# Routing a mixture of experts block by block, with an index list in place of copied rows

## The edit

The logits of a block are turned into choices, weights and positions inside the cross stage, while later blocks are computed; logits and counts share a bank with the scores. Each expert has a fixed region of 33 tiles in a list; a token's entry there is 16 bytes (weight, destination row, source row, and 1 for the first of its two experts). The list is filled with blanks in the context stage. The routing stage, the buffer `xs` and its clearing are gone. The expert stage loads a tile's entries, gathers the rows of `x2` by index, and adds the row itself to the first of the two outputs. The final stage adds the two outputs and normalises on ScalarE. The expert weights not loaded early are loaded during the last block, over buffers of the cross stage. Loops of the expert and final stages are written out. The core of the diff:

```diff
 def context_stage
+            nc.gpsimd.memset(blank[:], 0.0).then_inc(blank_set, 1)
...
+            sp.wait_ge(blank_set, 3)
+            sp.dma_start(s["list"].rearrange("(p n) c -> p n c", p=P), blank[:]).then_inc(stored, 16)
 def cross_stage, SyncE
-            def store_logits(n):
-                sp.wait_ge(lg_sb, n + 1)
-                sp.dma_start(lg_v[n], lg[:]).then_inc(lg_out, 16)
+                if n == BLOCKS - 1:
+                    sp.wait_ge(ss_done, BLOCKS)
+                    load_experts_late(sp, a, s)
+                    sp.wait_ge(sc_done, 3 * TILE_N)
+                    load_experts_last(sp, a, s)
             store_x2(BLOCKS - 1)
 cross_stage, GpSimd
+            def listed_rows(m, tiles):
+                pool.wait_ge(placed, m + 1)
+                for t in tiles:
+                    for k in R:
+                        nc.gpsimd.indirect_dma_start(
+                            out=s["list"], out_offset=bass.IndirectOffsetOnAxis(ap=idx[:, k, t:t + 1], axis=0),
+                            in_=ent[:, t, k, :], in_offset=None).then_inc(list_out, 16)
...
+            for n in range(BLOCKS):
+                for t in T:
+                    g = n * BLK + t
+                    normed(g)
+                    if g + 1 < TILE_N:
+                        add_mask(g + 1)
+                    if n >= 2 and t in (1, 2):
+                        listed_rows(n - 2, (2 * t - 2, 2 * t - 1))
+            for m in (BLOCKS - 2, BLOCKS - 1):
+                listed_rows(m, T)
+            pool.wait_ge(list_out, 16 * BLOCKS * BLK * 2)
 cross_stage, TensorE (scores(g, rider) runs the rider before the last bank of scores is handed on)
+            def counts(n, to):
+                pe.wait_ge(picked, n + 1)
+                flat = pick[:].rearrange("p t e -> p (t e)")
+                pe.matmul(to[:, 0:BLK * NE], con[:, C_LT:C_LT + P], flat, start=True, stop=True)
+                return pe.matmul(to[:, BLK * NE:2 * BLK * NE], con[:, C_ONE:C_ONE + P], flat, start=True, stop=True)
...
-                        scores(g + 2)
+                        if t == 2 and n:
+                            rider = lambda to, m=n - 1: logits(m, to)
+                        if t == 0 and n >= 2:
+                            rider = lambda to, m=n - 2: counts(m, to)
+                        scores(g + 2, rider)
 cross_stage, ScalarE
-                    if n == 1 and t == 1:
-                        for k in R:
-                            act.dma_start(s["xs"].rearrange("(m k) p d -> k p m d", k=2)[k],
-                                          empty[k][:].unsqueeze(1).broadcast_to([P, (FT + 1) // 2, ROW])
-                                          ).then_inc(zero_out, 16)
+                    if t == 3 and n:
+                        weights_exp(n - 1)
 cross_stage, VectorE (link: the next step waits for this one)
+            def shifted_logits(m):
+                link(V.tensor_reduce(row[:], lg[:], AX_X, ALU.max))
+                V.tensor_tensor(pr[:], lg[:], ex(row[:]), ALU.subtract).then_inc(shifted, 1)
+            def top_two(m):
+                dve.wait_ge(exped, m + 1)
...
+                V.tensor_scalar(pick[:], pick[:], 1.5, None, ALU.is_lt).then_inc(picked, 1)
...
+            def entries(m):
+                dve.wait_ge(counted, m + 1)
+                link(V.tensor_copy(cum[:, 0], cum[:, BLK]))
+                for t in T:
+                    link(V.tensor_tensor(cum[:, t + 1], cum[:, t], cnt[:, 1, t], ALU.add))
...
+                V.tensor_scalar(ent[:, :, :, 1:3], ids[:, :, :, 1:3], float(m * BT), None, ALU.add).then_inc(placed, 1)
+            def tile_list():
+                link(V.tensor_tensor(ct[:], cum[:, BLK], con[:, C_REG:C_REG + NE], ALU.subtract))
...
+                V.tensor_copy(s["tile_r"][:], skip[:]).then_inc(listed, 1)
+                V.tensor_copy(s["tile_e"][:], off[:]).then_inc(listed, 1)
...
+                    if t == 2 and n:
+                        shifted_logits(n - 1)
                     if t == 3 and n:
-                        logits_out(n - 1)
+                        top_two(n - 1)
+                    if t == 0 and n >= 2:
+                        entries(n - 2)
-def route_stage(nc, a, s):
...
 def expert_stage
+            for j in range(FT):                         # SyncE
+                q = j % 8
+                if j >= 8:
+                    sp.wait_ge(o_done, j - 7)
+                r = sp.value_load(tile_r[0:1, j:j + 1], min_val=0, max_val=NE * REGION - 1)
+                sp.dma_start(rows[q][:], lists[bass.ds(r, 1)].rearrange("n p c -> (n p) c")).then_inc(rows_in[q], 16)
-                sp.dma_start(xs[q][:], s["xs"][j][:, 0:D]).then_inc(xs_in[q], 16)
+            def gather(j):                              # GpSimd
+                q = j % 4
+                pool.wait_ge(idx_done, j + 1)
+                if j >= 4:
+                    pool.wait_ge(xT_done, j - 3)
+                    pool.wait_ge(kept_done, j - 3)
+                nc.gpsimd.indirect_dma_start(
+                    out=xs[q][:], out_offset=None, in_=s["x2"].rearrange("t p d -> (t p) d"),
+                    in_offset=bass.IndirectOffsetOnAxis(ap=idx[j % 8][:, 1:2], axis=0)).then_inc(xs_in[q], 16)
+            def scatter(j):
+                q = j % 4
+                pool.wait_ge(o_done, j + 1)
+                if j:
+                    pool.wait_ge(o_out[(j - 1) % 4], 16 * ((j - 1) // 4) + 16)
...
+            for j in range(ROW_LEAD):                   # ROW_LEAD = 2
+                gather(j)
+            for j in range(FT + 2):
+                if j + ROW_LEAD < FT:
+                    gather(j + ROW_LEAD)
+                if j >= 2:
+                    scatter(j - 2)
+                nc.scalar.activation(kept[j % 4][:], xs[j % 4][:], ACT.Copy, scale=rows[j % 8][:, 3:4]
+                                     ).then_inc(kept_done, 1)
-                nc.vector.tensor_scalar(o[q][:], o[q][:], end[q][:, 0:1], None, ALU.mult).then_inc(o_done[q], 1)
+                nc.vector.scalar_tensor_tensor(o[r][:], o[r][:], rows[j % 8][:, 0:1], kept[r][:], ALU.mult, ALU.add
+                                               ).then_inc(o_done, 1)
 def final_stage
+                    last = nc.scalar.activation(z[n][:, t, :], z[n][:, t, :], ACT.Identity, bias=shift[n][:, t:t + 1],
+                                                scale=rstd[n][:, t:t + 1])
-                    last = nc.vector.tensor_scalar(z[q][:, t, :], z[q][:, t, :], mv[q][:, t, 0:1],
-                                                rstd[q][:, t:t + 1], ALU.subtract, ALU.mult)
-                    nc.vector.tensor_tensor(z[q][:], z[q][:], x2[:, bass.ds(i * BLK * len(R) + q * BLK, BLK), :], ALU.add
-                                            ).then_inc(a_done[q], 1)
```

More of the change, by code:

```diff
@@ L1437, in cross_stage @@
         lg = sb("lg4", [P, BLK, NE])
+        pr = sb("pr4", [P, BLK, NE])
+        pick = sb("pick4", [P, BLK, NE])
+        wt = sb("wt4", [P, BLK, NE])
+        pos = sb("pos4", [P, BLK, NE])
+        cmp1, cmp2 = sb("cmp1_4", [P, BLK, NE, NE]), sb("cmp2_4", [P, BLK, NE, NE])
+        row = sb("row4", [P, BLK])
+        cnt = sb("cnt4", [P, 2, BLK, NE])
+        cum = sb("cum4", [P, BLK + 1, NE])
+        posf = sb("posf4", [P, 2, BLK])
+        idx = ctx.enter_context(nc.sbuf_tensor("idx4", [P, 2, BLK], I32))
+        ent = sb("ent4", [P, BLK, 2, ENT])
+        ids = sb("ids4", [P, BLK, 2, ENT])
+        k128 = sb("k128_4", [P, TILES])
+        many = sb("many4", [P, NE, TILES])
+        nt = sb("nt4", [P, NE])
+        ct = sb("ct4", [P, NE])
+        of = sb("of4", [P, FT, NE])
+        off = sb("off4", [P, FT])
+        skip = sb("skip4", [P, FT])
         stats = sb("stats4", [P, BLK, 6])
@@ L1596, in scores @@
                                        kT[b % 2][:, j].rearrange("p r c -> p (r c)"), start=True, stop=True)
+                    if k == 2 and rider:
+                        mm = rider(S[2][:, RIDE:RIDE + 2 * BLK * NE])
                     mm.then_inc(sc_done, 1)
@@ L1632, in x2_turned, with logits @@
                 mm.then_inc(x2T_done, 1)
-            def logits(n):
+            def logits(n, to):
                 pe.wait_ge(x2T_sb, n * 2 + 2)
@@ L1687, in _ @@
                         queries(m, jobs[2])
-                    if t == 3 and n:
-                        logits(n - 1)
+                    if t == 2 and n == BLOCKS - 1:
+                        logits(n - 1, X).then_inc(lg_done, 1)
+            pe.wait_ge(lg_sb, BLOCKS - 1)
+            counts(BLOCKS - 2, X).then_inc(cn_done, 1)
             for k in R:
                 x2_turned(BLOCKS - 1, k)
-            logits(BLOCKS - 1)
+            logits(BLOCKS - 1, X).then_inc(lg_done, 1)
+            pe.wait_ge(lg_sb, BLOCKS)
+            counts(BLOCKS - 1, X).then_inc(cn_done, 1)
         @block.scalar
@@ L1800, in _, with link, logits_out @@
                 x2_out_of_psum(BLOCKS - 1, k)
+            weights_exp(BLOCKS - 1)
         @block.vector
```

(236 more changed lines are left out.)

537 lines of the change are left out of this document (185 added, 352 removed).

## The program it belongs to

```python
x = _layernorm(x + _L0_xattn_ref(x, ctx_1024, _lenS2, ...))     # 16 heads of 64, 77 keys
x = _layernorm(x + _L0_ffn_ref(x, ...))

def _L0_ffn_ref(x, router_w, gate_w, gate_b, up_w, up_b, down_w, down_b):
    xf = x.reshape(b * s, d)                                    # 4096 x 256
    probs = jax.nn.softmax(xf @ router_w.T, axis=-1)            # 8 experts
    topv, topi = jax.lax.top_k(probs, 2)
    mask = jnp.zeros_like(probs).at[jnp.arange(n)[:, None], topi].set(1.0)
    probs = probs * mask
    probs = probs / (probs.sum(axis=-1, keepdims=True) + 1e-09)
    g = jnp.einsum('nd,edf->nef', xf, gate_w) + gate_b          # 256 -> 512
    u = jnp.einsum('nd,edf->nef', xf, up_w) + up_b
    h = jax.nn.silu(g) * u
    expert_out = jnp.einsum('nef,efd->ned', h, down_w) + down_b # 512 -> 256
    return jnp.einsum('ne,ned->nd', probs, expert_out)
```

## Baseline

| | before |
|---|---|
| median of 3 runs | 2104.84 us (2102.48 to 2108.71) |
| profiled execution, time | 2092.43 us |
| profiled execution, span | 2090.6 us |
| TensorE matmul busy | 1695.1 us (81%) |
| VectorE busy | 1111.5 us (53%) |
| ScalarE busy | 825.1 us (39%) |
| GpSimd busy | 543.5 us (26%) |
| last store of logits issued | 1473.59 us |
| first matmul of the expert stage | 1602.19 us |
| last scatter of the expert stage issued | 2023.75 us |

### Profiler output for the unedited kernel

One profiled execution on the slowest core, in us unless ns is written; L12 is line 12 of the kernel. 1 busy time (PEld: TensorE's weight loads), 2 busy tenths in 40 slices (PEclk: granted clock), 3 DMA queues, 4 the chain that ended last, 5 costly groups with the idle time before them and its releaser, 6 DMA issues. The chain is left out here.

```text
span 2090.6 us, 42789 instructions
## 1 busy us (share of the span) xinstructions
PE 1695.1 (81%) x15943; PEld 1250.2 (60%) x15944; DVE 1111.5 (53%) x2357; ACT 825.1 (39%) x1765; POOL 543.5 (26%) x554
## 2 busy tenths in 40 slices
PE   6989847999999999857698999997103999999960
PEld 3444426989988998734366777776101666666640
DVE  4999965565565556424154555555511444444438
ACT  4777742444344434424344555553001222222210
POOL 0222216230323030010043333333073222222220
PEclk9999977999999999978899999998556999999985
DMA  2323244232233221123407623000765111111126
GB/s 84 128 83 130 91 126 145 69 89 72 65 89 89 60 77 48 37 80 134 144 4 192 169 71 108 32 21 21 244 203 165 46 45 45 45 44 46 44 73 197
DMA packets 154861, 191.13 MB, mean 91 GB/s; under 512 B 34631, under 2 KB 116091, under 8 KB 154587
## 3 DMA queue, kind: packets, MB, share of 16 engines
q1 hardware_dynamic: 120395, 139.66, 21.5%
q10 hardware_dynamic: 24032, 27.34, 4.5%
q0 software_dynamic: 10288, 22.04, 3.1%
HBM read 115.72 MB, written 73.27 MB: 90 GB/s over the span
## 5 line engine op out<-in xcount | busy, mean ns | idle before, releaser
L2253 ACT ACTIVATE xsT<-pX 128x256 f32<-128x256 f32 x72 | 27.6, 383 | 422.1 <-PE pX L2194 422.1
L517 DVE SCALAR_TENSOR_TENSOR conv_y<-conv_in,taps,conv_y 128x512 f32<-128x512 f32 x192 | 165.2, 875 | 19.2 <-ACT conv_y L388 14.6
L2170 POOL DMA_INDIRECT y<-o,idx x71 | 71.4, 1006 | 312.2 <-DVE o L2312 312.2
L1616 PE MATMUL xO<-vw,aT 128*128 128x256 f32 (+1 forms) x640 | 146.2, 385 | 1.1 <-ACT aT L1731 1.1
L2290 DVE TENSOR_TENSOR g<-pG,b_gu 128x512 f32<-128x512 f32 x71 | 49.1, 692 | 166.8 <-PE pU L2209 166.8
L2209 PE MATMUL pG<-w_gu,xsT 128*128 x284 | 135.6, 601 | 1.3 <-ACT xsT L2253 1.1
L1616 PEld LDWEIGHTS xO<-vw,aT 128*128 128x128 f32 (+1 forms) x640 | 122.7, 194 | 23.2 <-issue 6.2
L1537 POOL TENSOR_TENSOR sc<-sc,den 128x1232 f32<-128x1232 f32 x32 | 71.9, 2248 | 245.9 <-DVE den L1841 245.9
L2226 PE MATMUL pD<-w_d,hT 128*128 x568 | 134.2, 380 | 0.0
L1564 PE MATMUL xQ<-x1T,xw_q 128*128 128x512 f32 x256 | 126.4, 617 | 8.9 <-ACT qT L1703 6.2
L2209 PE MATMUL pU<-w_gu,xsT 128*128 x284 | 133.5, 593 | 0.0
(11 more groups left out here) (289 smaller groups left out, 3830.2 us busy)
## 6 DMA issues: line engine op xcount, KB each, us to landing
qkvg<-tok SPq DMA_DIRECT2D x8, 2048.0 KB, 6.6
xs<-empty ACTq DMA_DIRECT2D x2, 4644.0 KB, 31.6
xs<-xs SPq DMA_DIRECT2D x72, 128.0 KB, 2.0
qkvg<-gate SPq DMA_DIRECT2D x8, 1024.0 KB, 8.8
step<-step SPq DMA_DIRECT2D x32, 256.0 KB, 4.6
qk<-qkvg SPq DMA_DIRECT2D x32, 256.0 KB, 5.5
vb<-qkvg SPq DMA_DIRECT2D x32, 256.0 KB, 4.7
gt<-qkvg SPq DMA_DIRECT2D x32, 256.0 KB, 2.6
```

Source lines behind the costliest of these rows:

```text
L517: y = nc.vector.scalar_tensor_tensor(conv_y[m % 4][:], conv_in[b][:, m, k:k + BT], taps[:, m, k:k + 1], conv_y[m % 4][:], ALU.mult, ALU.add)
L1616: mm = pe.matmul(O[:, (g % 2) * D:(g % 2 + 1) * D], aT[g % 2][0:rows(c), c, :], vw[b % 2][0:rows(c), c, :], start=c == 0, stop=c == KCH - 1)
L2170: nc.gpsimd.indirect_dma_start(out=s["y"].rearrange("t p d -> (t p) d"), out_offset=bass.IndirectOffsetOnAxis(ap=idx[q][:], axis=0), in_=o ...
```

## Measured

Change in run time: -5.2%.

The kernel after takes 1995.15 us (median of 4 runs, 1993.81 to 1996.04) against 2104.74 us before: a ratio of 0.9477, 95% interval 0.946 to 0.9493, or 109.6 us. The profiled executions, 2092.43 and 1993.81 us, have spans of 2090.6 and 1992.0 us, 98.6 us apart. The profiled execution of before was faster than all ten timed ones of the later experiments (2097.09 to 2110.48 us), so the traces can show only 98.6 of the 109.6 us.

| stretch (us) | before | after | difference |
|---|---|---|---|
| start to the first division of the cross stage | 1046.3 | 1047.2 | +0.9 |
| first to last of its 32 divisions | 401.3 | 413.2 | +11.9 |
| last division to the first transposition of the expert stage | 154.6 | 56.8 | -97.8 |
| from there to the first load of the final stage | 428.0 | 430.8 | +2.8 |
| final stage | 60.4 | 44.1 | -16.3 |

A forecast was written before the change was run, and what follows sets the result against it. The prediction took TensorE to bound the cross stage (busy 98.3 of 100 us) and the expert stage, with TensorE idle 128.8 us between them. Its terms: 2104.8 - 98 + 6 - 11 = 2002 us, range 1980 to 2032.

The forecast's parts named there:

- 98 us for this: Between last logits and first expert-stage matmul: the 128.8 us TensorE gap shrinks to 30 us, saving about 98 us.
- What remains of the gap: After the last logits: VectorE steps 10 us, eight entry writes with landing 12, load-to-transpose chain 8; 30 us in all.
- most of some 9 us of VectorE steps per block fits into its waits: Cross stage: softmax chain needs 10.84 us per tile, TensorE gives about 12.5, so most routing steps of seven blocks fit.
- plus 6 us in all: Cross stage: TensorE counts and steps delaying a maximum cost about 1 us per block net of dropped 9 MB clearing.
- The expert stage at 5.9 us per tile: Expert stage: stays bound by TensorE at about 5.9 us per tile, the gather issued two tiles ahead and hidden.
- The strongest rival: Expert stage: gather waits behind an earlier scatter, 7.5 us per tile, 71 tiles lose 114 us, near 2116 us; slower 0.03.
- The final stage, minus 11 us: Final stage: VectorE loses residual addition (9.8 us) and normalisation (11.0 us), but transfers of 12 MB then limit: minus 11 us.

## Looking back

### Why the prediction was nearly right, and the step that failed

**The main cause.** The kernel before copied rows through 64 indirect writes of GpSimd, 1.27 us apart, in a routing stage of its own, while TensorE did nothing for 128.8 us between the last logits and the first transposition of the expert stage. After, 56 of the 64 writes and the routing of all blocks but the last run while the other engines work on the cross stage, and the gap is 33.7 us. The prediction said 98 us for this; the traces show 95.1: the writes there take 70.6 us less, the routing ahead of the first write 27.4 us less (9.0 us instead of 36.5), and what follows the last write 2.9 us more. With all 64 small writes put back at the end, and only a buffer per block added for them, the kernel took 2064.2 us instead of 1995.2: 69 of the 109.6 us are the hidden writes alone. That the entries are 16 bytes rather than a row of 1,032 makes no write cheaper.

**What remains of the gap** was forecast as 30 us. The last block's VectorE steps took 8.8 us (10 forecast). The eight writes with their landing and the end of the stage took 19.7 us (12 forecast): after the last write had left GpSimd, 9.0 us passed until the first load of the expert stage, where a landing of 2 to 3 us had been assumed; no run takes these 9.0 us apart. The chain of list load, index, gather and transposition took 5.0 us (8 forecast).

**The step that failed: "most of some 9 us of VectorE steps per block fits into its waits", with a net cost of about 1 us per block and plus 6 us in all.** The last logits came 10.1 us later (1483.45 us against 1473.37). From the first to the last of GpSimd's divisions in the softmax the cross stage became 11.9 us longer, and that is the sum of two larger terms. The issuing of the 9 MB of clearing on ScalarE had cost 12.0 us: with it issued by SyncE the kernel before took 389.3 us between these points instead of 401.3. From there to the 413.2 us of after are 23.9 us, which the routing inside the stage costs if dropping the clearing gains no more than moving it (no run drops it alone; the seventh division after the first comes 87.7 us after it in both traces). Leaving out the 14 steps that choose experts and weights in five blocks takes 16.0 us of that away, 3.2 us per block, or an estimated 19.2 for the six blocks that are chosen in this stretch. The 48 writes there cost nothing: without them the stretch took 412.8 us. The entry steps and the counts have what is left, under 5 us by this sum, and no run takes that apart. The forecast counted spare time over all tiles of a block; but the choosing steps of a block all meet one tile, and they don't fit there, for two reasons. They stand between one tile's sum and the next tile's maximum, where VectorE has some 3.5 us free (from 1256.8 to 1260.2 us in one block) and they take over 4 by themselves. And a step that reads two operands in SBUF waited for GpSimd's division or mask addition, which run in just this place: a comparison took 2.74 us instead of 0.42. With sums over one operand in their place, as long by themselves, 10.8 of the 16.0 us were gone in the traces and 16.6 of 17.7 in the medians, so that the waits are two thirds of the cost or more.

**The expert stage at 5.9 us per tile** came as forecast: 421.6 us before and 423.5 us after from the first transposition to the last scatter, 5.94 and 5.96 us for each of 71 tiles. The strongest rival, a gather that lets a tile take 7.5 us, did not come about.

**The final stage, minus 11 us,** fits the trace in its mechanism and was too small in size: 60.4 us became 44.1, minus 16.3. VectorE lost the residual and the normalisation, and it now waits 18.6 us for loads, as forecast; about 12.6 MB in 44 us are quicker than had been assumed. This is read from the traces alone; no run changes this stage by itself.

**The sum** came to 2002 us against 1995.15 measured, and part of that closeness is luck. In the traces the gap gave 3 us less and the cross stage cost 4 us more than forecast, while the final stage gave 5 us more; the forecast terms make 103 us where the traces show 98.6 and the medians 109.6. The other 11 us are in no trace: the profiled execution of before took 2092.43 us, and the median is 2104.74. With the clearing moved to SyncE the median of the kernel before fell by 14.5 us and its profiled execution by 4.3: 12.0 us were gained in the cross stage and 7.8 lost to longer row writes. Waits between row writes, if other executions of before have them too, are thus one place where the 11 us may lie; this is not shown, and stays open.

### What to carry to other kernels

The row of indirect writes cost here by the number of writes, not by their bytes (1.27 us each for rows of 1,032 bytes, 1.28 for entries of 16): either make fewer of them or let another engine's work run beside them. Before small steps are put into the waits of a busy engine, look at which wait it is: steps that stand between a sum and the next maximum of the loop delay the loop, and steps with two operands in SBUF also waited for GpSimd's arithmetic at the same moment. A change that removes a transfer may gain from the engine that issued it, so look at the issuing queue as well as at the bandwidth.

### What the runs showed of the hardware

A VectorE step with two SBUF operands waited until GpSimd's running mask addition had ended: the comparison of 256 elements per partition took 2.74 us in six of its eight uses and 0.43 and 0.42 us in the other two, at the end of the stage, where GpSimd issues transfers only; sums over one operand of that size took 1.77 us for four beside the same GpSimd operation. The Trainium skill says in "SBUF — State Buffer", section "Who interferes with whom", that a VectorE instruction with two SBUF inputs contends with a GpSimd instruction that reads SBUF. The trace agrees, with these numbers. One operand alone is no safeguard: in the kernel with one-operand steps the product of a 128x32 tile with a constant took 0.79 us in each of five blocks and ended with the mask addition, against 0.18 us without it.

The wait also went the other way. The second entry write of a block started just after a two-operand subtraction of VectorE and took 2.14 to 2.22 us in all six blocks that are written before the last division, instead of 0.97:

```profile
1227.04 1.44 DVE L1992 TENSOR_TENSOR sc<-sc,mx 128x1232 f32<-128x1232 f32 x1
1227.11 2.22 POOL L1569 DMA_INDIRECT list<-ent,idx  x1 [0.30 <-issue]
```

It ended 0.85 us after the subtraction. No run takes this apart.

An indirect write of 128 rows with no such step beside it held GpSimd for 0.97 us and the next started 0.30 us later, at 1,032 bytes a row as at 16. The Trainium skill says in "DMA: Bandwidth & Descriptors", section "SWDGE vs HWDGE vs iDMA", that for transfers issued from GpSimd a core of GpSimd computes the descriptors in software. That the spacing does not go by bytes fits that; whether it goes by rows, which are 128 in both, no run here shows.

The issue of two plain transfers of 4.6 MB each held ScalarE's queue for 11.6 us, and SyncE's for 18.6 us, where loads of the experts' weights had been issued just before; on ScalarE the copies that TensorE needed stood behind it for 11.0 us, and without it there the stretch shrank by 12.0 us.
